# Experts' output biases added by VectorE instead of by row products on TensorE

**Profile.** The page is one execution under the profiler, slowest core; times in us unless marked ns, Lnnn a source line. Parts: engine busy times, 40 slices in busy tenths (PEclk is TensorE's granted clock), DMA queues, the critical chain, the costliest instruction groups (busy, mean ns, idle before and its releaser), DMA issues.

```text
span 3346.4 us, 61765 instructions
## 1 busy us (share of the span) xinstructions
PE 3231.4 (97%) x19412; PEld 2155.3 (64%) x19412; DVE 2448.6 (73%) x11694; ACT 2037.0 (61%) x6690; POOL 188.8 (6%) x312
## 2 busy tenths in 40 slices
PE   7879999999999999999999999999999999999989
PEld 5656665666666566665667666566666656666555
DVE  2977777778778777777877777777877877776632
ACT  4765657566575766657566565756657576665523
POOL 1000000000000000000000000000000000000000
PEclk9989999999999999999999999999999999999999
DMA  6111001010100101001010100101000010100000
GB/s 199 49 36 36 11 17 40 15 36 21 33 14 16 40 18 36 14 17 37 15 36 23 36 11 17 40 15 36 23 31 14 16 40 19 36 13 12 25 5 7
DMA packets 102867, 96.34 MB, mean 29 GB/s; under 512 B 17378, under 2 KB 97102, under 8 KB 102030
## 3 DMA queue, kind: packets, MB, share of 16 engines
q1 hardware_dynamic: 102542, 92.40, 8.9%
HBM read 75.39 MB, written 16.97 MB: 28 GB/s over the span
## 4 chain that ended last, share of the span: by engine, by line
PE 85%; DVE 6%; ACT 6%; issue 2%; SPq 1%; DMA 0%; POOL 0%; DVEq 0%; POOLq 0%; ACTq 0%
PE bank L1096 23%; PE bank L1111 11%; PE bank L1025 10%; PE bank L947 7%; PE bank L1039 7%; PE bank L907 6%; PE bank L924 4%; PE score L894 4%; PE bank L964 3%; PE bank L1048 2%; ACT kM L1276 1%; PE bank L930 1%; PE bank L1058 1%; PE bank L1072 1%; ACT probT L1242 1%
## 5 line engine op out<-in xcount | busy, mean ns | idle before, releaser
L1233 ACT ACTIVATE prob<-score,neg_max 128x128 f32<-128x128 f32 x2048 | 655.6, 382 | 207.2 <-DVE neg_max L1429 114.0
L1242 ACT ACTIVATE probT<-bank 128x512 f32<-128x512 f32 x512 | 310.5, 606 | 466.5 <-PE bank L907 465.6
L1025 PE MATMUL bank<-hB,w_m 128*128 128x512 f32 x1024 | 457.1, 593 | 0.0
L1446 DVE SCALAR_TENSOR_TENSOR prob<-left,prob 128x128 f32<-128x128 f32 x1024 | 244.6, 294 | 165.5 <-ACT prob L1233 161.3
L1096 PE MATMUL bank<-xnb,w_e 128*128 128x512 f32 x768 | 362.7, 595 | 0.0
L1096 PE MATMUL bank<-hB,w_e 128*128 128x512 f32 x768 | 361.2, 593 | 0.0
L1111 PE MATMUL bank<-w_e,hidden 128*128 128x256 f32 x1536 | 359.7, 379 | 0.4 <-ACT hB L1212 0.4
L907 PE MATMUL bank<-ident,prob 128*128 128x128 f32 x2048 | 316.0, 277 | 28.8 <-ACT probT L1242 13.8
L907 PEld LDWEIGHTS bank<-ident,prob 128*128 128x128 f32 x2048 | 239.2, 141 | 161.6 <-issue 113.2
L1025 PEld LDWEIGHTS bank<-hB,w_m 128*128 128x128 f32 x1024 | 186.1, 190 | 194.6 <-issue 169.3
L1327 ACT ACTIVATE z<-bank,vectors 128x128 f32<-128x128 f32 x896 | 261.1, 401 | 79.1 <-PE bank L1096 57.9
(11 more groups left out here) (200 smaller groups left out, 5246.6 us busy)
## 6 DMA issues: line engine op xcount, KB each, us to landing
gate_a<-gates SPq DMA_DIRECT2D x128, 128.0 KB, 3.2
ctx_a<-in_ctx SPq DMA_DIRECT2D x64, 128.0 KB, 2.1
ctxT_kept<-ctxT SPq DMA_DIRECT2D x64, 128.0 KB, 2.2
gate_b<-gates SPq DMA_DIRECT2D x16, 512.0 KB, 4.5
ctx_b<-in_ctx SPq DMA_DIRECT2D x16, 512.0 KB, 5.8
ctxT_b<-ctxT_kept SPq DMA_DIRECT2D x16, 512.0 KB, 6.5
out<-z SPq DMA_DIRECT2D x64, 128.0 KB, 1.7
x_late<-in_x SPq DMA_DIRECT2D x40, 128.0 KB, 3.1
```

Of the source, the lines that this page charges most:

```text
L1025: last = mm(ps[:, :], w_m1[:, kk, c0:c0 + P], hB[:, kk, :], start=kk == 0, stop=kk == KC - 1)
L1233: last = f_(prob[:, q, j, :], score[:, q, j, :], ACT.Exp, scale=float(D) ** -0.5, bias=neg_max[:, q, j:j + 1], **kw)
L1242: f_(probT[:, quarter_of(k), :, :].rearrange("p j n -> p (j n)"), ps[:, :], ACT.Copy).then_inc(d, 1)
L1446: last = v.scalar_tensor_tensor(prob[:, q, j, :], left[:, j, :], GONE, prob[:, q, j, :], ALU.is_equal, ALU.mult, accum_out=p_sum[:, u % 2, ...
```

**Starting point.**

| what | value |
|---|---|
| time, median of 3 runs | 3344.13 us (3341.76 to 3347.47) |
| the profiled execution's own time, its span | 3348.2 us, 3346.4 us |
| TensorE (PE) busy | 3231.4 us, 97% |
| VectorE (DVE) busy | 2448.6 us, 73% |
| ScalarE (ACT) busy | 2037.0 us, 61% |
| GpSimd (POOL) busy | 188.8 us, 6% |
| chain that ended last | PE 85%, DVE 6%, ACT 6%, issue 2% |
| mean granted TensorE clock | 0.99 |

**Reference program.**

```python
h = silu(einsum('btc,ecr->bter', combined, e_w1) + e_b1)
expert_out = einsum('bter,erh->bteh', h, e_w2) + e_b2
routed = sum(expert_out * router_probs[..., None], axis=-2)
g = sigmoid(silu(combined @ gate_w1 + gate_b1) @ gate_w2 + gate_b2)
refined_delta = g * (routed @ out_w + out_b)
return x + refined_delta
```

**Change tried.** The experts' output biases leave TensorE: only the gate's product keeps its row product. With half-probabilities r0, r1, r2 that add up to 0.5, the biases' share is 0.5 b0 + r1 (b1 - b0) + r2 (b2 - b0). The setup makes these three rows, on all partitions, by five row products (with a new row of minus ones in `row_of`) and three evictions of ScalarE, in two new folds at FOLDS' end. VectorE starts the sum from the first row in place of a plain multiplication, and adds the two others in two more instructions per sequence. `product` becomes another name of `xn`, and the residual waits until the transposes that read `xn` are done. All step tables but LAST are laid anew: the same steps in another order on every engine, with folds 29 and 30 added in FIRST.

```diff
-N_ROWS = E + 4
+R_MINUS = E + 4
+N_ROWS = E + 5
...
-    + [(name, i) for i in range(EC // 2) for name in ("turn_e2", "e2_out")]
+    + [(name, i) for i in range(EC // 2) for name in ("turn_e2", "e2_out")] + [("bias", 0), ("bias", 1)]
...
-        q2k2.6 turn.53 mlp_a.0 mlp_b.0 mlp_a.1 mlp_b.1 v.6 q1k1.6 mlp_a.2 mlp_b.2 scores.14 turn.54 mlp_a.3
-        turn.55 mlp_b.3 mlp_a.4 mlp_b.4 values.13 mlp_a.5 turn.56 mlp_b.5 mlp_a.6 mlp_b.6 turn.57 mlp_a.7
...
+        q2k2.6 turn.53 mlp_a.0 q1k1.6 mlp_b.0 v.6 mlp_a.1 scores.14 mlp_b.1 mlp_a.2 mlp_b.2 mlp_a.3 turn.54
+        mlp_b.3 mlp_a.4 mlp_b.4 mlp_a.5 turn.55 mlp_b.5 values.13 turn.56 mlp_a.6 mlp_b.6 project.7 turn.57
...
+        bias_mix = sb("bias_mix", [P, E, C])
...
-        product = sb("product", [P, 2, C])
         xn = sb("xn", [P, 2, C])
+        product = xn
...
-                pool.affine_select(out=row_of32[:, :, :], in_=row_of32[:, :, :], compare_op=ALU.not_equal, fill=1.0,
-                                   base=-32 * i, pattern=[[-1, N_ROWS], [0, P]], channel_multiplier=1)\
-                    .then_inc(s_const, 1)
-                pool.wait_ge(s_const, 8 + i)
+                pool.affine_select(out=row_of32[:, 0:R_MINUS, :], in_=row_of32[:, 0:R_MINUS, :],
+                                   compare_op=ALU.not_equal, fill=1.0, base=-32 * i,
+                                   pattern=[[-1, R_MINUS], [0, P]], channel_multiplier=1).then_inc(s_const, 1)
+                pool.affine_select(out=row_of32[:, R_MINUS, :], in_=row_of32[:, R_MINUS, :],
+                                   compare_op=ALU.not_equal, fill=-1.0, base=-32 * i,
+                                   pattern=[[0, P]], channel_multiplier=1).then_inc(s_const, 1)
+                pool.wait_ge(s_const, 9 + 2 * i)
...
+                elif name == "bias":
+                    for i, signs in enumerate((((0,), (1, R_MINUS)), ((2, R_MINUS),))[k]):
+                        for row in signs:
+                            last = mm(ps[:, i * C:(i + 1) * C], row_of[:, row, :], bias_parts[:, :],
+                                      start=row == signs[0], stop=row == signs[-1])
...
                         for j in chunks:
                             w = w_e2[:, j, :] if e < E else w_g2[:, j - EC, :]
-                            mm(o, hidden[:, j, k * P:(k + 1) * P], w, start=j == chunks[0], stop=False)
-                        last = mm(o, row_of[:, e, :], bias_parts[:, :], start=False, stop=True)
+                            last = mm(o, hidden[:, j, k * P:(k + 1) * P], w, start=j == chunks[0],
+                                      stop=e < E and j == chunks[-1])
+                        if e == E:
+                            last = mm(o, row_of[:, R_GATE, :], bias_parts[:, :], start=False, stop=True)
...
+                elif name == "bias":
+                    if k == 0:
+                        f_(bias_mix[:, 0, :], ps[:, 0:C], ACT.Copy, scale=0.5)
+                    last = f_(bias_mix[:, 1 + k, :], ps[:, (1 - k) * C:(2 - k) * C], ACT.Copy)
...
+                if ("turn_x", i - 1) in a_use:
+                    b, n = use_a("turn_x", i - 1)
+                    dve.wait_ge(filled[b], n + 1)
...
                     after(route_step[0])
-                    after(step(v.tensor_scalar(mix[:, k % 2, :], ps[:, 0:C], route[:, k, 0:1], None, ALU.mult)))
-                    v.scalar_tensor_tensor(mix[:, k % 2, :], ps[:, C:2 * C], route[:, k, 1:2], mix[:, k % 2, :],
-                                           ALU.mult, ALU.add).then_inc(d, 1)
+                    o = mix[:, k % 2, :]
+                    after(step(v.scalar_tensor_tensor(o, ps[:, 0:C], route[:, k, 0:1], bias_mix[:, 0, :],
+                                                      ALU.mult, ALU.add)))
+                    v.scalar_tensor_tensor(o, ps[:, C:2 * C], route[:, k, 1:2], o, ALU.mult, ALU.add).then_inc(d, 1)
+                    b, n = use_b("mix", 2 * k)
+                    dve.wait_ge(drained[b], n + 1)
+                    after(step(v.scalar_tensor_tensor(o, bias_mix[:, 1, :], route[:, k, 1:2], o, ALU.mult, ALU.add)))
+                    mix_step[0] = step(v.scalar_tensor_tensor(o, bias_mix[:, 2, :], route[:, k, 2:3], o,
+                                                              ALU.mult, ALU.add))
                 elif name == "mix1":
                     ps, d = take(use_b("mix", 2 * k + 1))
-                    b, n = use_b("mix", 2 * k)
-                    dve.wait_ge(drained[b], n + 1)
+                    after(mix_step[0])
```

More of the change, by code:

```diff
@@ L110 @@
     "pe": """
-        q2k2.6 turn.53 mlp_a.0 mlp_b.0 mlp_a.1 mlp_b.1 v.6 q1k1.6 mlp_a.2 mlp_b.2 scores.14 turn.54 mlp_a.3
-        turn.55 mlp_b.3 mlp_a.4 mlp_b.4 values.13 mlp_a.5 turn.56 mlp_b.5 mlp_a.6 mlp_b.6 turn.57 mlp_a.7
-        mlp_b.7 project.7 scores.15 mlp_down.0 turn.58 mlp_down.1 mlp_down.2 mlp_down.3 turn.59 mlp_down.4
+        q2k2.6 turn.53 mlp_a.0 q1k1.6 mlp_b.0 v.6 mlp_a.1 scores.14 mlp_b.1 mlp_a.2 mlp_b.2 mlp_a.3 turn.54
+        mlp_b.3 mlp_a.4 mlp_b.4 mlp_a.5 turn.55 mlp_b.5 values.13 turn.56 mlp_a.6 mlp_b.6 project.7 turn.57
@@ L114 @@
+        mlp_a.7 scores.15 mlp_b.7 turn.58 mlp_down.0 mlp_down.1 turn.59 mlp_down.2 mlp_down.3 mlp_down.4
         mlp_down.5 mlp_down.6 mlp_down.7 turn_ctx.7 turn_x.7 values.14 q1k1.7 q2k2.7 turn.60 turn_b.4 turn.61
         query.0 query.1 scores.16 match.0 turn_ctx.8 turn.62 v.7 turn.63 weights.0 values.15 evidence.0
-        evidence.1 turn.64 router.0 project.8 router_turn.0 expert_x.0 expert_v.0 turn.65 expert_x.1 expert_v.1
-        scores.17 turn.66 expert_x.2 turn.67 expert_v.2 expert_x.3 turn_x.8 expert_v.3 q1k1.8 values.16
@@ L118 @@
[L118 to L122, removed]
@@ L123 @@
-        scores.21 turn.82 mix1.2 turn.83 mix0.3 turn_x.10 turn_ctx.10 turn_b.3 values.20 mix1.3 turn.84
+        evidence.1 turn.64 router.0 project.8 router_turn.0 expert_x.0 turn.65 expert_v.0 expert_x.1 expert_v.1
+        scores.17 turn.66 expert_x.2 turn.67 expert_v.2 values.16 expert_x.3 turn.68 expert_v.3 expert_x.4
+        expert_v.4 expert_x.5 turn_x.8 expert_v.5 q1k1.8 q2k2.8 expert_x.6 expert_v.6 turn.69 scores.18 v.8
+        expert_x.7 turn.70 expert_v.7 turn.71 expert_x.8 values.17 expert_v.8 turn.72 expert_x.9 expert_v.9
@@ L124 @@
+        project.9 turn.73 expert_x.10 turn_ctx.9 turn.74 expert_v.10 scores.19 expert_x.11 turn.75 expert_v.11
+        expert_x.12 values.18 turn_x.9 expert_v.12 q1k1.9 expert_x.13 q2k2.9 turn.76 expert_v.13 turn.77 mix0.0
+        scores.20 turn.78 mix1.0 turn.79 v.9 mix0.1 values.19 turn.80 mix1.1 turn.81 project.10 turn.82
+        scores.21 mix0.2 mix1.2 turn.83 mix0.3 turn_x.10 turn_ctx.10 turn_b.3 values.20 turn.84 mix1.3
     """,
     "dve": """
-        mlp_b.0 mlp_b.1 soft.55 mlp_b.2 soft.56 pick.55 soft.57 v.6 mlp_b.3 invert.13 soft.58 mlp_b.4 mlp_b.5
@@ L127 @@
[L127 to L136, removed]
+        soft.55 mlp_b.0 v.6 soft.56 mlp_b.1 pick.55 mlp_b.2 mlp_b.3 invert.13 mlp_b.4 soft.57 soft.58 mlp_b.5
@@ new lines @@
+        output.13 pick.58 soft.59 mlp_b.6 soft.60 soft.61 mlp_b.7 pick.59 residual.7 soft.62 stats.7 invert.14
+        pick.62 norm.7 residual_b.0 residual_b.1 lnb.4 output.14 normb.4 soft.63 pick.63 invert.15 match.0
+        soft.64 normalise.0 v.7 output.15 soft.65 soft.66 router_turn.0 pick.66 soft.67 pick.67 route.0
+        residual.8 expert_v.1 invert.16 soft.68 soft.69 stats.8 expert_v.2 soft.70 pick.70 norm.8 expert_v.3
+        expert_v.4 output.16 soft.71 expert_v.5 expert_v.6 soft.72 pick.71 soft.73 invert.17 v.8 expert_v.7
@@ L137 @@
+        soft.74 expert_v.8 pick.74 output.17 soft.75 residual.9 expert_v.9 pick.75 soft.76 soft.77 stats.9
+        norm.9 expert_v.10 expert_v.11 invert.18 soft.78 output.18 pick.78 expert_v.12 soft.79 expert_v.13
+        pick.79 expert_end.0 mix0.0 soft.80 soft.81 soft.82 mix1.0 v.9 pick.82 invert.19 mix0.1 output.19
+        soft.83 pick.83 residual.10 mix1.1 soft.84 stats.10 lnb.3 mix0.2 normb.3 norm.10 mix1.2 invert.20 mix0.3
+        soft.85 output.20 turn_b.3 soft.86 mix1.3 pick.86
     """,
@@ L138 @@
     "act": """
[L139 to L148, removed]
@@ L149 @@
-        turn_ctx.10 turn_b.3 turn_x.10 soft.86 output.20 turn.84 mix1.3
+        turn.53 q2k2.6 mlp_a.0 soft.55 q1k1.6 mlp_a.1 mlp_a.2 mlp_a.3 mlp_a.4 turn.54 soft.56 turn.55 mlp_a.5
+        soft.57 soft.58 output.13 turn.56 mlp_a.6 soft.59 mlp_a.7 turn.57 turn.58 soft.60 soft.61 turn.59
+        soft.62 turn_ctx.7 turn_x.7 output.14 q1k1.7 turn.60 turn_b.4 q2k2.7 soft.63 turn.61 query.0 query.1
+        turn_ctx.8 match.0 turn.62 turn.63 weights.0 soft.64 output.15 evidence.0 evidence.1 turn.64 router.0
@@ new lines @@
+        soft.65 soft.66 soft.67 router_turn.0 turn.65 expert_v.0 expert_v.1 turn.66 turn.67 soft.68 soft.69
+        soft.70 expert_v.2 expert_v.3 turn.68 output.16 expert_v.4 turn_x.8 expert_v.5 soft.71 q1k1.8 q2k2.8
+        expert_v.6 turn.69 turn.70 turn.71 soft.72 expert_v.7 soft.73 soft.74 turn.72 output.17 expert_v.8
```

(71 more changed lines are left out.)

**Outcome.** Run time went down by 0.73%.

The changed kernel took 3321.87 us (median of 5 runs, 3318.55 to 3327.52), beside 3347.47 us for the kernel before on the same occasions. The ratio is 0.9927, with a 95% interval of 0.9917 to 0.9938: 24 us or 0.7% faster. The profiled execution took 3321.87 us, its span is 3320.1 us.

What follows compares the result with a forecast made beforehand. The prediction took TensorE to set the pace: 3344 us less 21 for row products, plus 0.5 for setup, plus about 2 for delayed softmax steps gave 3326 us, range 3309 to 3342.

Steps and rivals of the forecast that it cites:

- What a row product occupies: On TensorE in the 16 rounds: each of 192 removed row products occupies 0.11 us, so 21 us less.
- What the additions cost: On VectorE: 128 additions of 0.43 to 0.48 us, 55 to 62 us of work, delay later softmax steps about 2 us.
- VectorE's 720 idle us: Between 276 and 3234 us VectorE is busy for 2237.6 of 2958 us, so some 720 us are free.
- The way to end slower: Additions between softmax steps: half their 60 us reaches TensorE's queue, or new order idles as much; 3353 us; slower chance 0.12.
- The new tables: Step orders of all engines: can move the time either way by some 10 us, with little to gain beyond 44 us idle.
- TensorE's 44 idle us: Between 276 and 3234 us TensorE is busy for 2914.3 of 2958 us, leaving only 44 us free.
- The extra wait in the residual: In the residual: it awaits a turn TensorE runs before the product the residual needs anyway, so it costs nothing.
- the end: Between the last mix0 at 3339.8 us and last mix1 at 3342.5 us: the two additions, 0.96 us, fit the gap.

**Why the prediction's time was right, and which of its terms were not.**

The kernel became 24 us faster (3321.9 us, ratio 0.9927), and 3326 us with a range of 3309 to 3342 us had been predicted. The main cause of the gain is that 192 row products left TensorE, the engine that sets the pace. On the new step tables (the hand-laid orders of each engine's steps), taking them out alone brings 20.8 us, from 3336.2 to 3315.4 us. The rest is two terms that partly cancel: the additions on VectorE cost 6.5 us (3315.4 to 3321.9), and the new step tables brought 11 us even with the old row products in place (3347.3 to 3336.2). Together that is 25 us less; the spans of the two traces differ by 26.3 us.

| | old tables | new tables |
|---|---|---|
| row products on TensorE, no additions | 3347.3 us (before) | 3336.2 us |
| no row products, no additions (experts' biases left out) | 3328.2 us | 3315.4 us |
| no row products, additions on VectorE | 3371.1 us | 3321.9 us (the change) |

The kernel before took 3347.3 to 3347.5 us beside these, and 3344.2 us beside the one of 3328.2 us; by the ratios to it, too, the additions cost 43 us on the old tables.

Point by point:

- **What a row product occupies: right.** The prediction took the distance to the next start, 0.11 us, and not the listed 0.27 us, which is mostly overlap, and came to 21 us. 20.8 us were measured, 0.108 us each, and the trace has 0.109 us from start to start. The listed duration would have given 52 us. The Trainium skill, "TensorE: Matmul & The Clock Gate", section "Back-to-back issue gap", lists 262 cycles as the gap of a matmul with 256 columns at 2.4 GHz, by which one would be 109 ns, an estimate. The trace agrees.
- **What the additions cost: the step that was mis-sized.** The prediction read VectorE's 720 idle us over the whole middle as room, and put 2 us on the additions. They cost 6.5 us on the new tables and 43 us on the old ones. Idle time over the span is no room in the stretch where the work is added. In the round that was read, without row products and additions, the old order left VectorE 1.5 us of pauses from its first mix step to its last, for additions of 3.9 us, and the new order 4.8 us. With the additions that stretch grew by 2.9 us a round on the old tables and by 0.35 us on the new ones. On the old tables TensorE then waited 20.5 us in 15 rounds for the bank that VectorE empties in the third sequence's second mix step, and 11.9 us, where it had been 2.9 us, for VectorE's next delivery, the scaled attention output (`qT`), and the kernel took 3371 us. Moving one row maximum of 0.85 us from ahead of that mix step to behind the last ones changed nothing (3374 us): in the round that was read TensorE waited 0.8 us less for the bank and 0.8 us more for `qT`.
- **The way to end slower: the right mechanism, held back by the tables.** The prediction said that half of the additions' 60 us might reach TensorE's queue, for 3353 us. On the old tables the additions cost 43 us (3328.2 to 3371.1 us).
- **The new tables: taken as noise of 10 us either way, and they decide the sign.** With the new arithmetic they are worth 49 us (3371.1 against 3321.9), as they leave VectorE room for the additions; without the additions and the row products they are worth 13 us (3328.2 against 3315.4). With the old arithmetic they are worth 11 us, and the opening is the larger part: by the traces 8.5 of 12.0 us lie ahead of the first SwiGLU step on VectorE, and TensorE had done 19 more matmuls by then. The changed kernel with the old opening order took 3333.0 us. The argument that reordering has little to gain beyond TensorE's 44 idle us left out the opening, which lies outside that window, and its clock: between 200 and 225 us TensorE was granted 0.81 of its clock with the old opening order and 0.93 with the new one. How much of the gain is clock and how much is order stays open.
- **The extra wait in the residual, and the end: right.** With the shared tile in place but no additions, fifteen rounds on the old tables were 18.8 us shorter, where the 180 row products alone give 19.6. So that wait cost nothing that shows. The end, from the last round's last `mlp_b` on, was 123.1 us before and 122.6 us after.

So it is partly luck that the time came out 4 us from the forecast. Two terms were wrong in opposite directions: 4.5 us too little for the additions, and 11 us of gain left out for the tables. The kernel before, with two more runs, came to 3347.5 us, where the forecast started from 3344, and that took back another 3 us.

**What to carry to other kernels.**

Work is moved to a second engine at the price of its slack in the stretch where the work lands: add up that engine's pauses between the added steps there, and compare them with the added work, before looking at its busy share of the span. If the slack is short, the move and a new order of the steps are one change, and each has to be timed with the other: here the arithmetic alone was 24 us slower and with new tables 24 us faster. In the full queue seen here, moving one small step mended nothing: the wait only changed its name.

**What the runs showed of the hardware.**

- An addition with a per-partition scalar from `route` took 484 to 485 ns for 128x256 f32, whether its first operand lay in PSUM or in SBUF (L1647 and L1650 of the changed kernel), while the same instruction with a constant scalar took 425 ns (L1660). The Trainium skill, "VectorE: DVE Perf Modes", section "The TRN2 errata — SBUF-src ops pay a fixed extra latency per instruction", has (N+151)/0.96 ns for the f32 `tensor_tensor` addition. By it 256 elements would take 424 ns, an estimate for another instruction of the same size. The trace agrees with it for the constant scalar, and is 60 ns above it with the scalar from SBUF.
- In the opening, TensorE's granted clock differed between the two orders: between 200 and 225 us it was 0.64 in the kernel before and 0.93 in the changed one, though TensorE was listed busy for 19.2 us there in the slower order and 15.6 us in the faster (a row product is listed at 0.27 us at full clock, and at up to 0.42 us in the opening). With the changed arithmetic and the old opening order it was 0.81, at 16.9 us busy. In the 25 us ahead of these the clock had been 0.91 in the kernel before, 0.80 in the changed one and 0.93 in the third. What decides it stays open.
